# One kernel, four edits: gate logits with the weights held, the tables' products moved between engines, the mask's strips one step earlier, and one more way to build the attention's second factor

## The chip, the cores and the metric

The kernel runs on one core of one Trainium2 chip. The time is the device time of the whole program in microseconds (us), the median of three runs. Two kernels of this size can be told apart when they differ by about 0.3%.

## What is computed

A token matrix x of 4096 x 256 goes through two layers. Each layer is a graph attention over a 4096 x 4096 adjacency, added to x, and a mixture of experts of which each token takes its two best, added to x:

```python
e = leaky_relu(e_src[i] + e_dst[j]);  e = where(adj, e, -inf)
out = einsum('ijh,jhd->ihd', softmax(e), h)          # 4 heads of 64, then 8 heads of 32
x = x + elu(out)                                     # layer 0;  layer 1: x + out + bias
gate_logits = xn @ Wg + bg                           # 256 -> 8 experts
top_w, top_i = top_k(gate_logits, 2);  top_w = softmax(top_w)
y += top_w * (gelu(xn @ W1[e] + b1[e]) @ W2[e] + b2[e])   # hidden 1024, then 512
```

`xn` is the layer norm of x. All of it is float32 in the reference.

## The kernel before

The engines are TensorE (PE), VectorE (DVE), ScalarE (ACT), GpSimd (POOL) and SyncE (SP, which issues loads). Each layer runs four stages one after another, with a barrier between them; each engine's order in a stage is written out by hand, and waits on semaphores join them. The tags in the trace's names are L0p, L0a, L0g, L0e for layer 0 and L1p, L1a, L1g, L1e for layer 1.

- `project` (L0p, L1p) makes the attention's vectors. In layer 0 alone it also turns the adjacency into a transposed mask of bytes in 32 strips: PE transposes, DVE and ACT each move half of a strip from PSUM to the tile `MB` (`move`, L437 and L354), and ACT stores a group of four strips to DRAM (`store`, L344), as soon as both have moved it. The first 16 steps go with the 16 pairs of token tiles; the last 8 go with 8 units of work in which DVE makes `TM` (`rise`, L488), ACT casts it into `UV` (L391) and POOL or DVE takes the rest (`low`).
- `attention` (L1a) works on 4 blocks of 1024 rows, in each on 8 heads, in each on 16 tiles `t` of 256 columns. The softmax's exponential of a leaky sum is a sum of two products, so that only a step function of the scores is needed. ACT makes the step of one half of each tile with a sigmoid (L585), DVE that of the other half (L640), except in the tiles of `ON_ACT` = (7, 9, 11), where ACT makes both. DVE masks the result with a bitwise and into `M1` (L650). PE then does for each tile 16 pairs of matmuls: `M1` against both halves of `UV` (132 columns, L690) and the mask `MB` against the second half (66 columns, L692). At the fifth tile of a head ACT copies the finished head out of PSUM (`evacuate`, L572), and DVE combines it in 7 parts between its tiles 7 to 13. A head needs 13 steps and 16 masks of DVE, 19 sigmoids and one copy of ACT, and 512 matmuls of PE.
- `attention_split` (L0a) does the same for layer 0 with 128x2048 bytes at a time and, for every tile, a second factor `M0` = `M1` xor `MB` (L792), each with its own half of `UV` (L855: 130 columns, L862: 65).
- `residual_gate` (L0g, L1g) adds x, norms it and finds the experts' tokens. Its first half runs over 8 groups of 4 token tiles: DVE adds and takes the statistics, ACT norms (`norm`, L1027: 4 instructions), PE transposes 8 tiles of 128x128 (`turn`, L984), ACT copies them to `XT` (`copy`), and PE makes the logits (`logit`, L992) with each 128x128 tile of `XT` as the loaded weights and the 8 columns of `WG` streamed. All logits lie in one PSUM tile `pl`, which DVE reads when the last group is done (L1096). Its second half ranks the tokens and builds tables in 4 groups: DVE makes `AT` (L1142), `BB` (L1144) and `AA`'s second half (L1145), POOL makes `AA`'s first half (L974), and PE multiplies them (L1010); DVE reads the product at L1156.
- `experts` (L0e, L1e) runs the two matmuls of 71 tiles of tokens.

Of the kernel before, what the change touches and what calls it, by code (L numbers as in the profile page):

```python
# [1457 lines left out]
```

## Time and profile before

| | us |
|---|---|
| median of 3 runs | 2573.8 (2567.14 to 2575.07) |
| the profiled execution | 2565.43 |
| its span in the trace | 2563.6 |

The profiled execution took 1.8 us more than its span and 8.4 us less than the median. By time the stages are: L0p 0 to 141, L0a 142 to 657, L0g 657 to 760, L0e 761 to about 1300, L1p to 1423, L1a to 2168, L1g to 2268, L1e to 2563. Over the span the page gives PE 88% busy, DVE 72%, ACT 59% and POOL 16%. A row of a timeline has the start, the duration, the engine, the line, what is written and read, the count of instructions, and in brackets the idle time ahead and what ended it. A row of a window has its bounds and length, the busy time (and instructions) of PE, PE's weight loads, DVE, ACT and POOL, then PE's granted clock, the DMA share and GB/s. A clock of 1.00 is 2.4 GHz and 0.50 is 1.2 GHz, and values between are windows with both.

### The profile page before, as it was taken

How to read it: one execution, taken by the hardware profiler on the slowest of the kernel's cores; microseconds unless marked ns; L12 is line 12 of the kernel's file. 1: busy time of each engine (PE TensorE's matmuls, PEld its weight loads, DVE VectorE, ACT ScalarE, POOL GpSimd, SP SyncE). 2: the span in 40 equal slices, each digit the busy share in tenths (PEclk: the TensorE clock that was granted, in tenths of full speed). 3: DMA queues.
4: the chain of work that ended last, by engine and by line, in shares of the span. 5: the costliest groups of instructions: out<-in, count | busy, mean ns of one | idle time of the engine just before them, and what ended most of it. 6: DMA issues, size and time to landing. Idle time of an engine off the chain costs nothing. (4 is left out here: it accounts for less than half of the span.)

```text
span 2563.6 us, 87227 instructions
## 1 busy us (share of the span) xinstructions
PE 2246.5 (88%) x35514; PEld 2167.0 (85%) x35514; DVE 1850.9 (72%) x3000; ACT 1515.5 (59%) x1786; POOL 422.9 (16%) x337
## 2 busy tenths in 40 slices
PE   7579999999639999999953799999999997659998
PEld 6479999999638999999942799999999997659997
DVE  6779898989664444444448899899898997555554
ACT  5588888878502222112224899899999996413332
POOL 1200000000023333333200000000000000046675
PEclk9789999999659999999977899999999998569999
DMA  7731111110518222222242001102102001455443
GB/s 261 245 130 53 53 53 53 59 46 12 184 51 273 52 39 38 36 37 39 28 111 93 27 20 60 61 28 70 45 28 94 28 12 42 160 151 101 71 76 51
DMA packets 129160, 196.64 MB, mean 77 GB/s; under 512 B 22416, under 2 KB 82992, under 8 KB 128496
## 3 DMA queue, kind: packets, MB, share of 16 engines
q1 hardware_dynamic: 84176, 136.03, 16.1%
q0 software_dynamic: 27264, 37.82, 9.2%
q10 hardware_dynamic: 17312, 16.98, 1.9%
q8 instruction: 301, 4.93, 0.8%
q14 instruction: 107, 0.88, 0.1%
HBM read 136.32 MB, written 54.47 MB: 74 GB/s over the span
## 5 line engine op out<-in xcount | busy, mean ns | idle before, releaser
L690 PE MATMUL L1a_po<-L_UV,L1a_M 128*128 128x132 f16 x8192 | 725.8, 223 | 62.2 <-DVE L1a_M L650 55.3
L690 PEld LDWEIGHTS L1a_po<-L_UV,L1a_M 128*128 128x128 fp8e4 x8192 | 724.0, 98 | 62.8 <-issue 62.8
L692 PE MATMUL L1a_po<-L_UV,L_MB 128*128 128x66 f16 x8192 | 725.7, 194 | 0.0
L692 PEld LDWEIGHTS L1a_po<-L_UV,L_MB 128*128 128x128 fp8e4 x8192 | 722.3, 99 | 0.0
L585 ACT ACTIVATE L1a_SS<-L_SB,L_BIGD 128x1024 fp8e4<-128x1024 f32 x608 | 640.6, 1144 | 13.6 <-DVE L1a_M L650 12.9
L758 ACT ACTIVATE L0a_SS<-L_SB,L_BIGD 128x1024 fp8e4<-128x1024 f32 x384 | 412.3, 1143 | 77.6 <-DVE L0a_M L792 77.4
L650 DVE TENSOR_TENSOR L1a_M<-L1a_SS,L_MB 128x512 uint32<-128x512 uint32 x512 | 350.6, 685 | 50.7 <-PE L1a_po L692 29.1
L1305 ACT ACTIVATE L0e_GT<-L0e_HB 128x512 f32<-128x512 f32 x142 | 89.4, 630 | 406.1 <-DVE L0e_HB L1335 405.9
L640 DVE TENSOR_SCALAR L1a_SS<-L_SB,L_NEGD 128x1024 uint8<-128x1024 f32 x416 | 309.9, 746 | 6.0 <-issue 4.6
L862 PE MATMUL L0a_po<-L_UV,L0a_M 128*128 128x65 f16 x8192 | 278.4, 194 | 0.0
L855 PE MATMUL L0a_po<-L_UV,L0a_M 128*128 128x130 f16 x4096 | 256.3, 222 | 19.7 <-issue 10.2
L1258 PEld LDWEIGHTS L0e_p<-L0e_XT,L0e_WS 128*128 128x128 f32 x2272 | 266.8, 193 | 6.7 <-issue 2.4
L1258 PE MATMUL L0e_p<-L0e_XT,L0e_WS 128*128 128x128 f32 x2272 | 267.4, 277 | 2.8 <-DVE L0e_WS L1325 2.8
L862 PEld LDWEIGHTS L0a_po<-L_UV,L0a_M 128*128 128x128 fp8e4 x8192 | 269.1, 98 | 0.0
L1269 PE MATMUL L0e_py<-L0e_W,L0e_GT 128*128 x1136 | 256.8, 379 | 0.0
L855 PEld LDWEIGHTS L0a_po<-L_UV,L0a_M 128*128 128x128 fp8e4 x4096 | 237.4, 98 | 20.2 <-issue 20.2
L1269 PEld LDWEIGHTS L0e_py<-L0e_W,L0e_GT 128*128 128x128 f32 x1136 | 210.7, 190 | 25.5
L1344 DVE TENSOR_TENSOR L0e_YS<-L0e_py,L0e_B 128x256 f32<-128x256 f32 x71 | 30.1, 424 | 208.9 <-PE L0e_py L1269 208.9
L790 DVE TENSOR_TENSOR L0a_M<-L0a_SS,L_MB 128x1024 uint32<-128x1024 uint32 x128 | 156.4, 1222 | 28.6 <-PE L0a_po L862 23.6
L1227 POOL DMA_INDIRECT y_rows<-L0e_YS,all_IDX x71 | 118.7, 1671 | 322.1 <-DVE L0e_YS L1347 308.9
L1293 ACT ACTIVATE L1e_XT<-L1e_px,L1e_GB 128x128 f32<-128x128 f32 x142 | 57.2, 453 | 185.8 <-PE L1e_px L1246 184.0
L792 DVE TENSOR_TENSOR L0a_M<-L0a_M,L_MB 128x1024 uint32<-128x1024 uint32 x128 | 156.8, 1225 | 4.4
(318 smaller groups left out, 2697.0 us busy)
## 6 DMA issues: line engine op xcount, KB each, us to landing
L_MB<-mask_t SPq DMA_DIRECT2D x28, 1024.0 KB, 5.2
L_SB<-L_s_rows SPq DMA_DIRECT2D x48, 512.0 KB, 3.8
L0p_rows<-in_adj SPq DMA_DIRECT2D x32, 512.0 KB, 5.0
mask_t<-L_MB ACTq DMA_DIRECT2D x8, 2048.0 KB, 11.1
L0e_W<-in_L_ffn_W SPq DMA_DIRECT2D x16, 1024.0 KB
L1e_W<-in_L_ffn_W SPq DMA_DIRECT2D x16, 512.0 KB
L_OUT<-in_x SPq DMA_DIRECT2D x8, 512.0 KB, 6.8
L0g_Y<-in_x SPq DMA_DIRECT2D x8, 512.0 KB, 8.2
```

The costliest lines, as they stand in the source:

```text
L585: last = nc.scalar.activation(SS[:, u % NS, :].bitcast(F8).rearrange("p (i b) -> p b i", b=2)[:, b, :], SB[:, h % NSB, :], ACT.Sigmoid, bi ...
L640: nc.vector.tensor_scalar(SS[:, u % NS, :].rearrange("p (i b) -> p b i", b=2)[:, 1, :], SB[:, h % NSB, :], NEGD[:, 2 * t + 1, h:h + 1], fl ...
L650: nc.vector.tensor_tensor(M1[:, u % NM, :].bitcast(U32), SS[:, u % NS, :].bitcast(U32), MB[:, t, :].bitcast(U32), ALU.bitwise_and).then_in ...
L690: nc.tensor.matmul(o[:, 0:2 * W], m1[:, u % NM, q, bi, bj], uv, start=j == 0 and at == 0, stop=j == NT - 1, skip_group_check=True)
L692: last = nc.tensor.matmul(o[:, 2 * W:3 * W], mb[:, t, q, bi, bj], uv[:, W:2 * W], start=False, stop=j == NT - 1, skip_group_check=True)
L758: last = nc.scalar.activation(SS[:, q % NS, tt, :].bitcast(F8).rearrange("p (i b) -> p b i", b=2)[:, b, :], SB[:, h % NSB, :], ACT.Sigmoid ...
L790: nc.vector.tensor_tensor(M1[:, q % NM].bitcast(U32), SS[:, q % NS].bitcast(U32), mb, ALU.bitwise_and).then_inc(cut, 1)
L792: nc.vector.tensor_tensor(M0[:, q % NM].bitcast(U32), M1[:, q % NM].bitcast(U32), mb, ALU.bitwise_xor).then_inc(masked, 1)
L855: nc.tensor.matmul(sums[:, h % 2, a, bi, 0:2, :], m1[:, q % NM, tt, a, bi, bj], UV[:, h, j, 0:2, :], start=j == 0 and bi == 0, stop=j == N ...
L862: last = nc.tensor.matmul(sums[:, h % 2, a, bi, 2, :], m0[:, q % NM, tt, a, bi, bj], UV[:, h, j, 2 + part, :], start=False, stop=j == NT - ...
L1258: last = nc.tensor.matmul(p1[:, (s * HV + v) % 2, q, :], WS[:, s % 2, c, h:h + P], XT[:, s % 2, c, :], start=c == 0, stop=c == KC - 1)
L1269: last = nc.tensor.matmul(py[:, s % 2, 0:DM], GT[:, s % 2, h, :], w, start=h == 0, stop=h == HT - 1)
```

## The change

Three functions are edited, in four places.

1. `project`, layer 0: ACT and DVE do `move(T)` ahead of what they wait for after the token tiles, and every later `move` stands one unit earlier. The last move is done ahead of the last cast.
2. `attention`: tile 13 is added to `ON_ACT`, so that ACT makes 20 sigmoids and DVE 12 steps a head. For the tiles 7 and 11 (`CUT`) DVE also makes `M0` = `M1` xor `MB`; PE does 16 matmuls of 66 columns with `M1` and, at the start of the next tile, 16 of 66 columns with `M0` in place of the 16 pairs.
3. `residual_gate`, logits: the 8 columns of `WG` are the loaded weights and 512 columns of `XT` are streamed. The result is 8 partitions x 512 tokens, which ACT copies to `LT` (`row`), and which PE transposes back in 4 pieces (`back`) into `pl`.
4. `residual_gate`, tables: POOL does nothing. DVE makes `AA`'s first half and ACT its second.

```diff
             act.dma_start(s_rows.rearrange("h (t r) -> (h t) r", t=T), SR[:].rearrange("r m b -> r (m b)")).then_inc(s_stored, 16)
+            move(T)
             act.wait_ge(args, 1)
...
                 nc.scalar.copy(UV[:, h, :, 2 * g, 0:D], TM[:, n % 2]).then_inc(hi_done, 1)
-                move(T + n)
+                if n + 1 < NU:
+                    move(T + n + 1)
...
             nc.vector.tensor_reduce(MX[:, H:H + 1], MT[:], X, ALU.max).then_inc(maxes, 1)
+            move(T)
             dve.wait_ge(all_max, 1)
...
                 rise(n)
-                move(T + n - 1)
+                move(T + n)
                 if n % 2 or not strips:
                     low(n - 1)
-            move(T + NU - 1)
...
-    ON_ACT = (7, 9, 11)
+    ON_ACT = (7, 9, 11, 13)
+    CUT = (7, 11)
...
+                    if (t - NM) % U in CUT:
+                        dve.wait_ge(cut, ic + (NC + cuts(u - NM + 1)))
...
                     nc.vector.tensor_tensor(M1[:, u % NM, :].bitcast(U32), SS[:, u % NS, :].bitcast(U32), MB[:, t, :].bitcast(U32),
                                             ALU.bitwise_and).then_inc(masked, 1)
+                    if t in CUT:
+                        c = NC * h + CUT.index(t)
+                        dve.wait_ge(masked, iu + (C_MASKED + u + 1))
+                        dve.wait_ge(cut_summed, ic + (c + 1))
+                        nc.vector.tensor_tensor(M0[:, c % NM0, :].bitcast(U32), M1[:, u % NM, :].bitcast(U32), MB[:, t, :].bitcast(U32),
+                                                ALU.bitwise_xor).then_inc(cut, 1)
...
+                        if t - 1 in CUT:
+                            c = NC * h + CUT.index(t - 1)
+                            wait_apart(pe, tally, cut, ic + (NC + c + 1))
+                            for bj in range(2):
...
+                                for k in range(NI):
+                                    q, bi = divmod(k, 2)
+                                    last = nc.tensor.matmul(place(k)[:, 2 * W:3 * W], m0[:, c % NM0, q, bi, bj], uv[:, W:2 * W], start=False,
+                                                            stop=False, skip_group_check=True)
+                            last.then_inc(cut_summed, 1)
                         wait_apart(pe, tally, masked, iu + (C_MASKED + u + 1))
...
+                                if t in CUT:
+                                    last = nc.tensor.matmul(o[:, 0:W], m1[:, u % NM, q, bi, bj], uv[:, 0:W], start=False,
+                                                            stop=False, skip_group_check=True)
+                                    continue
...
-        @block.gpsimd
-        def _(pool):
...
-                pool.wait_ge(tiled, g + 1)
-                nc.gpsimd.tensor_tensor(AA[:, v, 0, :], AT[:, v, :], nth, ALU.mult).then_inc(counted, 1)
...
             def logit(g):
                 pe.wait_ge(xt_ready, g + 1)
+                if g >= 2:
+                    pe.wait_ge(lt_ready, g - 1)
+                for c in range(KC):
+                    last = nc.tensor.matmul(pr[0:E, g % 2, :], WG[:, c, :], XT[:, g % 2, c].rearrange("p r m -> p (r m)"), start=c == 0, stop=c == KC - 1)
+                last.then_inc(gated, 1)
+
+            def back(g):
+                pe.wait_ge(lt_ready, g + 1)
                 for i in range(R):
                     n = R * g + i
-                    for c in range(KC):
-                        last = nc.tensor.matmul(pl[:, n * E:(n + 1) * E], XT[:, g % 2, c, i, :], WG[:, c, :], start=c == 0, stop=c == KC - 1)
+                    last = nc.tensor.transpose(pl[:, n * E:(n + 1) * E], LT[:, g % 2, i * P:(i + 1) * P], ident[0:E, 0:E])
                 last.then_inc(logits, 1)
...
                 turn(g)
                 logit(g - 1)
+                if g >= 2:
+                    back(g - 2)
             logit(NG - 1)
+            back(NG - 2)
+            back(NG - 1)
...
+            def row(g):
+                act.wait_ge(gated, g + 1)
+                if g >= 2:
+                    act.wait_ge(logits, g - 1)
+                nc.scalar.copy(LT[:, g % 2, :], pr[0:E, g % 2, :]).then_inc(lt_ready, 1)
...
                 if g:
                     copy(g - 1)
+                if g >= 2:
+                    row(g - 2)
             copy(NG - 1)
+            row(NG - 2)
+            row(NG - 1)
             act.wait_ge(diff, 1)
             nc.scalar.activation(EE[:], DF[:], ACT.Exp).then_inc(ex, 1)
+            for g in range(G):
+                v = slice(g * GN, (g + 1) * GN)
+                act.wait_ge(tiled, g + 1)
+                nc.scalar.activation(AA[:, v, 1, :], AT[:, v, :], ACT.Copy, scale=own[:, 0:1]).then_inc(owned, 1)
...
-                nc.vector.tensor_scalar(AA[:, v, 1, :], AT[:, v, :], own[:, 0:1], None, ALU.mult).then_inc(spread, 1)
+                nc.vector.tensor_tensor(AA[:, v, 0, :], AT[:, v, :], nth, ALU.mult).then_inc(spread, 1)
```

The order of three engines shows where the edits stand. On DVE, in the first head of L1a, from the step of tile 6 on. Before (L640 is a step, L650 a mask):

```order
L640 TENSOR_SCALAR L1a_SS<-L1_SB,L1_NEGD 128x1024
L650 TENSOR_TENSOR L1a_M1<-L1a_SS,L1_MB 128x512 x2
L640 TENSOR_SCALAR L1a_SS<-L1_SB,L1_NEGD 128x1024
L650 TENSOR_TENSOR L1a_M1<-L1a_SS,L1_MB 128x512 x2
L640 TENSOR_SCALAR L1a_SS<-L1_SB,L1_NEGD 128x1024
L650 TENSOR_TENSOR L1a_M1<-L1a_SS,L1_MB 128x512 x2
L640 TENSOR_SCALAR L1a_SS<-L1_SB,L1_NEGD 128x1024
L650 TENSOR_TENSOR L1a_M1<-L1a_SS,L1_MB 128x512
L640 TENSOR_SCALAR L1a_SS<-L1_SB,L1_NEGD 128x1024
L650 TENSOR_TENSOR L1a_M1<-L1a_SS,L1_MB 128x512
```

And after (L654 is a step, L666 a mask, L672 the xor of a tile of `CUT`):

```order
L654 TENSOR_SCALAR L1a_SS<-L1_SB,L1_NEGD 128x1024
L666 TENSOR_TENSOR L1a_M1<-L1a_SS,L1_MB 128x512 x2
L654 TENSOR_SCALAR L1a_SS<-L1_SB,L1_NEGD 128x1024
L666 TENSOR_TENSOR L1a_M1<-L1a_SS,L1_MB 128x512
L672 TENSOR_TENSOR L1a_M0<-L1a_M1,L1_MB 128x512
L666 TENSOR_TENSOR L1a_M1<-L1a_SS,L1_MB 128x512
L654 TENSOR_SCALAR L1a_SS<-L1_SB,L1_NEGD 128x1024
L666 TENSOR_TENSOR L1a_M1<-L1a_SS,L1_MB 128x512 x2
L654 TENSOR_SCALAR L1a_SS<-L1_SB,L1_NEGD 128x1024
L666 TENSOR_TENSOR L1a_M1<-L1a_SS,L1_MB 128x512
L672 TENSOR_TENSOR L1a_M0<-L1a_M1,L1_MB 128x512
L666 TENSOR_TENSOR L1a_M1<-L1a_SS,L1_MB 128x512
```

An xor stands right behind the mask of tiles 7 and 11, the mask of the next tile right behind the xor, and the step of tile 13 is gone.

On PE, the first groups of L0g. Before (L984 transposes, L992 logits):

```order
L984 MATMUL L0g_pt<-all_ident,L0g_XR 128x128 x16
L992 MATMUL L0g_pl<-L0g_WG,L0g_XT 128x8 x8
L984 MATMUL L0g_pt<-all_ident,L0g_XR 128x128 x8
L992 MATMUL L0g_pl<-L0g_WG,L0g_XT 128x8 x8
L984 MATMUL L0g_pt<-all_ident,L0g_XR 128x128 x8
```

And after (L1019 transposes, L1027 logits, L1034 the transposes back):

```order
L1019 MATMUL L0g_pt<-all_ident,L0g_XR 128x128 x16
L1027 MATMUL L0g_pr<-L0g_XT,L0g_WG 8x512 x2
L1019 MATMUL L0g_pt<-all_ident,L0g_XR 128x128 x8
L1027 MATMUL L0g_pr<-L0g_XT,L0g_WG 8x512 x2
L1034 MATMUL L0g_pl<-all_ident,L0g_LT 128x8 x4
L1019 MATMUL L0g_pt<-all_ident,L0g_XR 128x128 x8
```

Eight matmuls a group became two, and four small transposes of the group before the last one joined them. On ACT, the end of L0p before (L391 the cast, L354 the moves, L344 a store):

```order
L391 CAST L_UV<-L0p_TM 128x32x64
L354 ACTIVATE L_MB<-L0p_pm 128x8x128 x2
L344 DMA mask_t<-L_MB 2048x1x1024
L391 CAST L_UV<-L0p_TM 128x32x64
L354 ACTIVATE L_MB<-L0p_pm 128x8x128 x2
L344 DMA mask_t<-L_MB 2048x1x1024
```

And after (L392 is the cast):

```order
L392 CAST L_UV<-L0p_TM 128x32x64
L354 ACTIVATE L_MB<-L0p_pm 128x8x128 x2
L344 DMA mask_t<-L_MB 2048x1x1024
L392 CAST L_UV<-L0p_TM 128x32x64
L354 ACTIVATE L_MB<-L0p_pm 128x8x128 x2
L392 CAST L_UV<-L0p_TM 128x32x64
L344 DMA mask_t<-L_MB 2048x1x1024
```

The last pair of moves now stands ahead of the last cast.

## Rows read from the trace of the kernel before

**Rows 1.** Windows in L1a, length, then busy us: block boundary; one plain head.
```profile
1788.00:1815.47 27.47, 23.77 (x507) 23.65 (x505) 21.27 (x37) 24.13 (x22) 0.00 (x0) 0.94 0.30 101
1843.60:1866.03 22.43, 22.43 (x517) 22.43 (x514) 21.27 (x37) 21.29 (x20) 0.00 (x0) 1.00 0.08 27
```

**Rows 2.** Groups by line in L1a: ACT's sigmoids; busy, mean ns, idle before.
```profile
L585 ACT ACTIVATE L1a_SS<-L_SB,L_BIGD 128x1024 fp8e4<-128x1024 f32 x608 | 640.6, 1144 | 13.6 <-DVE L1a_M L650 12.9
```

**Rows 3.** ACT's timeline at an evacuation inside layer 1's attention.
```profile
1866.03 1.48 ACT L572 COPY L1a_OE<-L1a_po 128x1584 f32<-128x1584 f32 x1 [1.14 <-PE L1a_po L692]
```

**Rows 4.** DVE's timeline in one head of layer 1's attention.
```profile
1844.07 0.68 DVE L650 TENSOR_TENSOR L1a_M<-L1a_SS,L_MB 128x512 uint32<-128x512 uint32 x1
1844.67 0.75 DVE L640 TENSOR_SCALAR L1a_SS<-L_SB,L_NEGD 128x1024 uint8<-128x1024 f32 x1
...
1851.38 0.69 DVE L650 TENSOR_TENSOR L1a_M<-L1a_SS,L_MB 128x512 uint32<-128x512 uint32 x1 [0.42 <-DVE L1a_R L609]
```

**Rows 5.** PE's timeline in attention of layer 0.
```profile
301.69 2.18 PE L862 MATMUL L0a_po<-L_UV,L0a_M 128*128 128x65 f16 x64
```

**Rows 6.** DVE's timeline at the start of layer 0's attention.
```profile
147.36 1.23 DVE L790 TENSOR_TENSOR L0a_M<-L0a_SS,L_MB 128x1024 uint32<-128x1024 uint32 x1 [3.12 <-issue]
148.62 1.23 DVE L792 TENSOR_TENSOR L0a_M<-L0a_M,L_MB 128x1024 uint32<-128x1024 uint32 x1
```

**Rows 7.** DVE's timeline at a block boundary of layer 1's attention.
```profile
1790.99 1.42 DVE L640 TENSOR_SCALAR L1a_SS<-L_SB,L_NEGD 128x1024 uint8<-128x1024 f32 x2 [2.29 <-issue]
```

**Rows 8.** L0g, first half: a window; timelines of ACT, PE and DVE.
```profile
685.00:690.00 5.00, 5.00 (x26) 5.00 (x25) 4.64 (x14) 3.23 (x6) 0.00 (x0) 0.50 0.66 229
...
702.93 2.07 ACT L1027 ACTIVATE L0g_XR<-L0g_Y,L0g_NB,L0g_RS 128x256 f32<-128x256 f32 x4
...
705.55 3.42 PE L992 MATMUL L0g_pl<-L0g_WG,L0g_XT 128*128 128x8 f32 x16
710.56 6.83 PE L992 MATMUL L0g_pl<-L0g_WG,L0g_XT 128*128 128x8 f32 x32
...
717.50 0.42 DVE L1096 TENSOR_TENSOR L0g_LG<-L0g_pl,L0g_BG 128x256 f32<-128x256 f32 x1 [17.00 <-PE L0g_pl L992]
```

**Rows 9.** ACT and DVE timelines at layer 1's logits.
```profile
2209.72 2.06 ACT L1027 ACTIVATE L1g_XR<-L1g_Y,L1g_NB,L1g_RS 128x256 f32<-128x256 f32 x4
...
2225.10 0.42 DVE L1096 TENSOR_TENSOR L1g_LG<-L1g_pl,L1g_BG 128x256 f32<-128x256 f32 x1 [19.43 <-PE L1g_pl L992]
```

**Rows 10.** Layer 1's experts: PE's timeline; then a window early in them.
```profile
2495.15 1.89 PE L1269 MATMUL L1e_py<-L1e_W,L1e_GT 128*128 x8
...
2276.00:2288.00 12.00, 9.72 (x41) 8.98 (x42) 2.96 (x5) 4.64 (x9) 3.04 (x4) 0.50 0.84 307
```

**Rows 11.** Windows in layer 1's projection and in layer 0's, where PE only transposes.
```profile
1330.00:1335.00 5.00, 3.70 (x19) 2.86 (x20) 4.86 (x13) 2.17 (x5) 0.00 (x0) 1.00 0.00 0
120.00:140.00 20.00, 12.40 (x102) 9.79 (x100) 13.53 (x11) 12.01 (x10) 7.88 (x2) 0.50 0.87 285
```

**Rows 12.** Tables of layer 0: timelines of DVE, POOL and PE.
```profile
743.79 1.33 DVE L1142 TENSOR_TENSOR L0g_AT<-all_slots,L0g_TP 128x1136 f16<-128x1136 f32 x1
745.26 4.22 DVE L1144 TENSOR_TENSOR L0g_BB<-all_places,L0g_TP 128x2048 f16<-128x2048 f16 x1
749.83 1.33 DVE L1142 TENSOR_TENSOR L0g_AT<-all_slots,L0g_TP 128x1136 f16<-128x1136 f32 x1
...
745.25 2.08 POOL L974 TENSOR_TENSOR L0g_AA<-L0g_AT,all_counters 128x1136 f16<-128x1136 f16 x1 [3.96 <-DVEq L1143]
...
756.00 2.08 PE L1010 MATMUL L0g_pq<-L0g_AA,L0g_BB 128*128 128x142 f16 x16 [3.97 <-DVE L0g_AA L1145]
```

**Rows 13.** DVE's timeline: the first BB of layer 1's tables.
```profile
2240.79 2.29 DVE L1144 TENSOR_TENSOR L1g_BB<-all_places,L1g_TP 128x2048 f16<-128x2048 f16 x1
```

**Rows 14.** Timelines of layer 0's projection: ACT's last cast; POOL's last.
```profile
135.28 1.90 ACT L391 CAST L_UV<-L0p_TM 128x2048 f16<-128x2048 f32 x1
...
137.26 3.81 POOL L258 TENSOR_TENSOR L_UV<-L0p_TM,L_UV 128x2048 f16<-128x2048 f32 x1 [8.57 <-ACT L_UV L391]
```

More of the change, by code:

```diff
@@ L526, in attention @@
     PARTS = 7
-    ON_ACT = (7, 9, 11)
+    ON_ACT = (7, 9, 11, 13)
+    CUT = (7, 11)
+    NC = len(CUT)
+    NM0 = 2
     K = U - len(ON_ACT)
@@ L532, in attention @@
         M1 = sb("M1", [P, NM, 2 * IB], U8)
+        M0 = sb("M0", [P, NM0, 2 * IB], U8)
         OE = sb("OE", [P, 2, NI, 3, 2, D1], F32)
@@ L538, in attention, with cuts @@
         po = ps("po", [P, 2, 4, 512], F32)
-        stepped_act, stepped_dve, summed, masked, evacuated, combined, parted = (sem(n) for n in
-            ("stepped_act", "stepped_dve", "summed", "masked", "evacuated", "combined", "parted"))
+        stepped_act, stepped_dve, summed, masked, evacuated, combined, parted, cut, cut_summed = (sem(n) for n in
+            ("stepped_act", "stepped_dve", "summed", "masked", "evacuated", "combined", "parted", "cut", "cut_summed"))
         C_SUM, C_MASKED, C_EV, C_COMB = U * H, U * NSB, 2, 2
+        def cuts(u):
+            h, t = divmod(u, U)
+            return NC * h + sum(x < t for x in CUT)
         block = ctx.enter_context(nc.Block())
@@ L559, in _ @@
                     wait_apart(sp, tally, summed, iu + (U * (H - 1) + 4 * (g + 1)))
+                    if any(t < 4 * (g + 1) for t in CUT):
+                        wait_apart(sp, tally, cut, ic + sum(t < 4 * (g + 1) for t in CUT))
                     if g:
@@ L600, in _ @@
             dve.sem_inc(combined, C_COMB)
+            dve.sem_inc(cut, NC)
             def combine(ip, ih, it, h, part):
@@ L687, in _ @@
                                 q, bi = divmod(k, 2)
-                                bank, at = divmod(k, PER)
-                                o = po[:, h % 2, bank, at * 3 * W:(at + 1) * 3 * W]
-                                nc.tensor.matmul(o[:, 0:2 * W], m1[:, u % NM, q, bi, bj], uv, start=j == 0 and at == 0,
+                                o = place(k)
+                                if t in CUT:
+                                    last = nc.tensor.matmul(o[:, 0:W], m1[:, u % NM, q, bi, bj], uv[:, 0:W], start=False,
+                                                            stop=False, skip_group_check=True)
+                                    continue
+                                nc.tensor.matmul(o[:, 0:2 * W], m1[:, u % NM, q, bi, bj], uv, start=j == 0 and k % PER == 0,
                                                  stop=j == NT - 1, skip_group_check=True)
@@ L892, in residual_gate @@
         BG = sb("BG", [P, E], F32)
+        LT = sb("LT", [E, 2, R * P], F32)
         LG = sb("LG", [P, NT, E], F32)
@@ L929, in residual_gate @@
         x_loaded = [sem(f"x_loaded{g}") for g in range(NG)]
-        w_loaded, exps, added, stats, std, scaled, normed, turned, xt_ready = (sem(n) for n in
-            ("w_loaded", "exps", "added", "stats", "std", "scaled", "normed", "turned", "xt_ready"))
-        stored, logits, chain, diff, ex, hot, weighed, ranked, spread, tiled, counted, listed = (sem(n) for n in
-            ("stored", "logits", "chain", "diff", "ex", "hot", "weighed", "ranked", "spread", "tiled", "counted", "listed"))
+        w_loaded, exps, added, stats, std, scaled, normed, turned, xt_ready, gated, lt_ready = (sem(n) for n in
+            ("w_loaded", "exps", "added", "stats", "std", "scaled", "normed", "turned", "xt_ready", "gated", "lt_ready"))
+        stored, logits, chain, diff, ex, hot, weighed, ranked, spread, tiled, owned, listed = (sem(n) for n in
+            ("stored", "logits", "chain", "diff", "ex", "hot", "weighed", "ranked", "spread", "tiled", "owned", "listed"))
         block = ctx.enter_context(nc.Block())
@@ L966, in _ @@
             sp.wait_ge(stored, 48 * NG + 32)
-        @block.gpsimd
-        def _(pool):
-            for g in range(G):
-                v = slice(g * GN, (g + 1) * GN)
-                nth = counters[:].rearrange("p n k -> p (n k)")[:, v].rearrange("p (v a) -> p v a", a=1).broadcast_to([P, GN, TILES])
-                pool.wait_ge(tiled, g + 1)
-                nc.gpsimd.tensor_tensor(AA[:, v, 0, :], AT[:, v, :], nth, ALU.mult).then_inc(counted, 1)
         @block.tensor
@@ L1007, in _ @@
                 pe.wait_ge(spread, g + 1)
-                pe.wait_ge(counted, g + 1)
+                pe.wait_ge(owned, g + 1)
                 for v in range(g * GN, (g + 1) * GN):
@@ L1033, in copy @@
                 if g >= 2:
-                    act.wait_ge(logits, g - 1)
+                    act.wait_ge(gated, g - 1)
                 if affine:
```

14 lines of the change are left out of this document (11 added, 3 removed).

## The prediction

> **What bounds the kernel now.** I read the busy shares first, then windows cut at the four edits, and in each the timelines of the engines that wait.
>
> In L1a PE is the bound. In a plain head it is busy 22.43 us of 22.43 at the full clock, with DVE at 21.27 and ACT at 21.29 [rows 1]; ACT's one wait is 1.14 us for PE at the evacuation [rows 3]. A block boundary stretches a head to 27.47 us, of which PE works 23.77. In the gates' first half PE is the bound at 1.2 GHz: 5.00 of 5 us busy, a group every 710.56 - 705.55 = 5.01 us, of which 3.42 are logits and the rest transposes [rows 8]. It runs behind ACT, whose last norm begins at 702.93, while DVE reads the logits at 717.50. Layer 1 is alike (2209.72, 2225.10) [rows 9]. In the tables DVE is the bound: a group every 749.83 - 743.79 = 6.04 us, 4.22 of it BB, which lies beside POOL's 2.08 [rows 12]; the same BB takes 2.29 where POOL has not begun [rows 13]. L0p ends with a chain of casts: ACT's at 135.28 and POOL's last, which ends at 141.07 [rows 14].
>
> **L0p: +0.7 (-4 to +3).** No work is added. The strips are moved and stored one unit earlier, but the exponentials and the first `rise` wait behind one more pair of moves. Two ACT moves are some 2 us and DVE's alike, so about 3 us at the start. This is won back at the end, where one move fewer stands behind the last cast; but the last cast now stands behind its moves. I put it at 136 instead of 135.28, so POOL ends at 141.8: +0.7. If the early stores free the later moves a unit sooner, -4; if nothing is won back, +3.
>
> **L1a: -8 (-23 to 0).** The 16 pairs of a cut tile now are 32 matmuls of about 66 columns. Layer 0 has 64 of 65 columns in 2.18 us, the last alone about .19, so (2.18 - .19)/63 = 31.6 ns each [rows 5]; a pair costs 63 ns against 22.43/256 = 87.6. Two tiles of 16 pairs in 32 heads are 1024 pairs, 24 ns each: PE is relieved of 24 us, .75 a head, to 21.7.
>
> DVE now holds the period. Its own work in a head is 21.27 + .42 that it always waits behind its own sum [rows 4], less three times .08 by which an operation's end lies beside the next one's start, 21.45. The step of tile 13 goes: .75 - .08 = .67. An xor must wait for its own mask, as in layer 0, where the second operation begins 1.26 us after the first of 1.23 [rows 6]: .68 + .03 = .71, twice. 21.45 - .67 + 1.43 = 22.2; if the two new semaphore waits cost .07 each, 22.4. ACT gets one more sigmoid, 1.144 less some .1 of overlap [rows 2]: 21.29 + 1.05 = 22.3, less the overlap of the wait that goes. Both are just under 22.43. I take 22.3 to 22.35, so .1 a head, 3 us in 32 heads.
>
> The boundaries cost 27.47 - 22.43 = 5.0 us each, three times. There PE loses 3.70 us of idle time and some at the lower clock. DVE's own stop there is 2.29 [rows 7]; a head of 22.2 with that stop alone would be 24.5, 3 us under 27.47. So between 0 and 9 us are caught up in all three, and I take 5. Together -8; -23 if DVE and ACT hid all (the floor of PE), and 0 if the xors cost what the cut saves.
>
> **Gate logits: -5 over both layers (-12.6 to +15.2).** A group's logits become 2 matmuls of 512 columns in float32. L1e has float32 passes of 256 columns at the full clock: eight in 1.89, the first .38, so .216 each [rows 10]; 512 columns in four passes are 8 x .216 = 1.73 at 2.4 GHz and 3.4 at 1.2, the same as before. The 8 transposes of a group take 5.01 - 3.42 = 1.6 at 1.2 GHz and half of that at 2.4, so the 4 back, with fewer rows each, add at most .8 to .9, or .4. So the edit wins only if PE's clock is high: 1.75 + .4 + .8 = 3.0 a group, below the supply of DVE, which is busy 4.64 of a group's 5 us; at the low clock 3.4 + .9 + 1.6 = 5.9 to 6.0 against 5.01.
>
> High: the end follows ACT's last norm. It ends at 702.93 + 2.07 = 705.0, and the added copies of 8x512 (ACT is busy 3.23 of 5 us, so they mostly fill its idle time) push it to about 705.6. Behind it come transposes .8, copy 1, logits 1.75, `row`, `back` and their waits, 6.2 us in all: the logits stand at 711.8, -5.7, and in layer 1 at 2218.2, -6.9. Low only in this tail, it is 11.3 us: 716.9 and 2223.3, -2.4 together. Low throughout, PE has .95 a group more than now: +7.6, twice +15.2.
> What the clock will do the rows leave open. In L1p PE runs at 1.00 with 3.70 of 5 us busy, on float32 matmuls of 272 columns and transposes; in L0p, with transposes alone, 12.40 of 20 us busy go at .50 [rows 11]; and L1e begins with .50 at 9.72 of 12 busy [rows 10]. The new logits resemble L1p's, so I lean to high in one of the two layers or late in both, -5.
> The Trainium skill (TensorE: Matmul & The Clock Gate, Part 4: PE-mode transpose) says that a transpose does not count as PE's being busy for the clock; the second row of L0p agrees. By that rule 2.5 of the new group's 5.9 us count for nothing, and the sum would have +15.2 here, not -5.
>
> **Tables: -9 over both layers (-15 to -6).** POOL's product goes, so BB falls from 4.22 to 2.29 (an interval of 2.21) [rows 13]. The tensor_scalar of .50 goes to ACT, where 1136 elements take some 1.25 us, by the sigmoid of 1024 in 1.144 [rows 2], beside BB. AA's first half comes to DVE: two 16-bit sources of 1136, one of them a repeated number. It lies between .50 (the tensor_scalar that goes) and 1.33 (AT, the same size with a repeated operand); it is nearest to AT, which has its form, 1.25 from start to start. A group is 1.48 + 2.21 + 1.25 = 4.94 against 6.04: -1.10, eight groups -8.8; at .50, -1.9 a group, -15. If ACT's product is late by .3, -6. Behind the last group PE's 16 matmuls of 2.08 (756.00) [rows 12] stay in the chain as before.
> The Trainium skill (VectorE: DVE Perf Modes, What auto-detection actually checks) has it that two sources go at two elements a cycle only if every tensor is 16-bit with step 1 or -1. The repeated operand has step 0, so that rule gives AT's 1.33 as well; by an all-16-bit reading it would be about .75, and the sum 4.6 us lower.
>
> **Sum.** +.7 - 8 - 5 - 8.8 = -21 on the span, 2563.6 to 2542.6. The profiled execution was 8.4 us under the median; on the median, 2573.8 - 21 = 2552.8, and I say 2552.5.
>
> **Rivals.**
> - *The clock stays low in both gates.* Logits +15 and not -5, so -1 in all: about 2573. For it, L0p's row at .50; against it, L1p's at 1.00.
> - *L1a gives nothing*, since DVE's 22.4 or ACT's 22.3 with their waits stay at PE's 22.43 and the boundaries are loaded by transfers, not by PE: -13, 2561. For it, the margins of .1 us; against it, that PE has .75 a head to spare. With L0p's gain or loss it is -10 to -17.
> - *Both clocks high and the product fast*: -12.6 - 15 - 8 = -35, down to 2540 with .1 a head less for L1a.
> - *Slower: ACT takes L1a over.* ACT has 22.3 of work, and if its wait of 1.14 at the evacuation stays, because PE still finishes a head late when the second halves of tile 11 push into tile 12, a head takes 22.34 + 1.04 = 23.4, +.95 a head, +30: in all +17, 2591. It decides from a wait of about .6 on, where the 13 us of the gates are used up. Against it: PE with .75 us of slack ends the head earlier, and ACT runs up to 4 tiles ahead.
> - *The edit of L0p loses*, +3, if the exponentials come late and nothing is won back: inside the range.
>
> **How the numbers follow.** The forecast (-12 to -30) .44; both clocks high or the product fast (-30 to -38) .14; L1a gives nothing (-8 to -17) .19; both clocks low (-1, within 7.7) .15; slower through ACT .08. The predicted time is the forecast's. The range runs from 2535 (2573.8 - 38, the gains' bounds) to 2574, which takes in the low clocks; .08 lie above and a little below. About 0.3% or 7.7 us is what a measurement can tell from no change: faster .77, same .15, slower .08.
>
> **What the changed profile would show.** L1a: a plain head of 22.3 with PE near 21.7 busy, no wait of ACT above .3 at the copy of the evacuation, the xors at .69. If a head is over 22.43, the term is wrong. Gates: PEclk above .50 in 685 to 715, and DVE's first read of the logits at 712 to 717; at 725 the low clock has won. Tables: groups of 4.94, BB at 2.29 and the new product at 1.33. L0p: the last POOL operation ends within 4 us of 141. I am wrong as a whole if ACT or PE's clock moves to a bound that I have taken as slack.

## The result: 0.4% faster, half of the forecast

| | median us | ratio to before (95% interval) |
|---|---|---|
| before | 2574.8 (20 runs) | |
| after | 2564.0 (20 runs) | 0.9959 (0.9952 to 0.9966) |

The kernel became 10.8 us faster; 21 were forecast. The profiled execution of before was a short one: its span is 2563.6 us, that of a second profile 2574.0, and the 10 us lie in the first two stages (L0g begins at 658.9 in the one, at 670.4 in the other). The stages behind these agree within half a microsecond, but for L1e, which is 1.4 us shorter in the second profile. So the stages are compared and not the spans:

| kernel | first step of L0a at | L0g begins at | L0g | L1a | L1g | ratio |
|---|---|---|---|---|---|---|
| before | 142.8 | 658.9 | 99.3 | 746.2 | 96.4 | |
| before_again | 148.4 | 670.4 | 99.3 | 746.6 | 96.4 | |
| after | 150.9 | 673.9 | 89.1 | 750.9 | 84.7 | 0.9959 |
| only_attention | 143.9 | 666.1 | 99.6 | 740.0 | 96.1 | 0.9971 |
| only_gates | 145.8 | 668.7 | 89.4 | 761.7 | 84.6 | 0.9983 |
| only_logits | 145.5 | 663.2 | 93.7 | 761.5 | 88.9 | 1.0000 |
| only_strips | 147.7 | 668.0 | 99.4 | 746.1 | 96.5 | 1.0018 |
| after_pad64 | 152.4 | 671.6 | 89.2 | 747.4 | 84.7 | 0.9927 |
| before_pad144 | 146.6 | 664.3 | 99.3 | 778.7 | 96.2 | 1.0136 |
| no_strips_pad64 | 146.1 | 665.2 | 89.4 | 746.3 | 84.5 | 0.9932 |
| after_gatepad64 | 150.9 | 667.1 | 89.3 | 740.0 | 84.7 | 0.9905 |
| no_strips_gatepad64 | 142.7 | 664.1 | 89.1 | 740.2 | 84.4 | 0.9889 |
| cut_only | 144.6 | 668.0 | 99.3 | 756.5 | 96.6 | 1.0039 |
| act_only | 143.8 | 665.0 | 99.3 | 747.1 | 96.3 | 1.0003 |

A gate is counted from its first operation to DVE's read of the tables' product, L1a from DVE's first step to the first operation of the gate behind it. The table alone says most: the gates gave 10.2 + 11.7 us, and L1a lost 4.7.

**The gates' logits.** Of the changed kernel: a window ahead of the first logits and one among them, PE's logits of the first group and of a later one, ACT's copy of a row tile, and DVE's first reads of the logits in both layers.

```profile
690.00:695.00 5.00, 2.17 (x11) 1.80 (x10) 4.67 (x15) 3.23 (x6) 0.00 (x0) 0.50 0.66 229
700.00:712.00 12.00, 9.01 (x44) 3.62 (x42) 11.24 (x33) 9.43 (x19) 0.00 (x0) 1.00 0.67 237
...
695.49 3.58 PE L1027 MATMUL L0g_pr<-L0g_XT,L0g_WG 128*8 128x512 f32 x4
...
703.97 1.88 PE L1027 MATMUL L0g_pr<-L0g_XT,L0g_WG 128*8 128x512 f32 x4
...
717.81 0.57 ACT L1094 COPY L0g_LT<-L0g_pr 8x512 f32<-8x512 f32 x1
...
726.66 0.42 DVE L1156 TENSOR_TENSOR L0g_LG<-L0g_pl,L0g_BG 128x256 f32<-128x256 f32 x1 [11.27 <-PE L0g_pl L1034]
...
2227.08 0.42 DVE L1156 TENSOR_TENSOR L1g_LG<-L1g_pl,L1g_BG 128x256 f32<-128x256 f32 x1 [12.00 <-PE L1g_pl L1034]
```

PE is at 1.2 GHz while it only transposes, and the first group's streamed matmuls still run at that clock (3.58 us for four). From the next group on they take 1.88 us, at 2.4 GHz, and in this window the clock stays there although PE now idles a quarter of the time. Against [rows 8, 9] DVE's read has come from 58.6 to 52.8 us behind the gate's start in layer 0, and from 55.8 to 48.4 in layer 1: -5.8 and -7.4.

**The tables.** DVE's `BB`, the product that it took from POOL, and the next `AT`; then ACT's product.

```profile
747.30 2.29 DVE L1205 TENSOR_TENSOR L0g_BB<-all_places,L0g_TP 128x2048 f16<-128x2048 f16 x1 [0.15 <-DVE L0g_AT L1203]
749.50 1.34 DVE L1206 TENSOR_TENSOR L0g_AA<-L0g_AT,all_counters 128x1136 f16<-128x1136 f16 x1
750.76 1.33 DVE L1203 TENSOR_TENSOR L0g_AT<-all_slots,L0g_TP 128x1136 f16<-128x1136 f32 x1
...
747.23 1.25 ACT L1113 ACTIVATE L0g_AA<-L0g_AT,all_own 128x1136 f16<-128x1136 f16 x1 [3.71 <-DVEq L1204]
```

`BB` takes 2.29 instead of 4.22, the new product 1.34, ACT's 1.25 beside `BB`. A group is 4.95 us against 6.04 [rows 12]; the stretch from the logits to the product's read is 36.3 us in both layers, 40.7 before: -8.7 in all.

**L1a, a plain head of a later block.** The window, ACT's 20 sigmoids between two evacuations, and DVE at a cut tile.

```profile
1850.72:1873.08 22.36, 22.04 (x515) 21.71 (x512) 21.68 (x38) 22.32 (x23) 0.00 (x0) 1.00 0.09 27
...
1852.08 21.09 ACT L598 ACTIVATE L1a_SS<-L_SB,L_BIGD 128x1024 fp8e4<-128x1024 f32 x20
...
1856.98 0.69 DVE L666 TENSOR_TENSOR L1a_M<-L1a_SS,L_MB 128x512 uint32<-128x512 uint32 x1
1857.80 0.69 DVE L672 TENSOR_TENSOR L1a_M<-L1a_M,L_MB 128x512 uint32<-128x512 uint32 x1
...
1859.81 0.69 DVE L666 TENSOR_TENSOR L1a_M<-L1a_SS,L_MB 128x512 uint32<-128x512 uint32 x1 [0.42 <-ACT L1a_SS L598]
```

PE has .3 us to spare, DVE .7, and ACT none: one copy and 20 sigmoids fill the head, 1.36 + 21.0 = 22.36. An xor begins .82 behind its mask's start, not .71. ACT's wait for PE [rows 3] is gone.

**L1a, a block boundary.** PE's loop in L1a runs once for each block, and at a boundary it returns to its start. Here is PE's first matmul behind the return at the second boundary, then the last one ahead of its next stop and the one behind it; below, the waits of the whole stage (us in total, times, longest), and last the first matmul behind the same return in before.

```profile
1800.03 0.22 PE L732 MATMUL L1a_po<-L_UV,L1a_M 128*128 128x132 f16 x1 [3.04 <-DVE L1a_M L666]
...
1800.99 0.22 PE L732 MATMUL L1a_po<-L_UV,L1a_M 128*128 128x132 f16 x1
1805.76 0.24 PE L734 MATMUL L1a_po<-L_UV,L_MB 128*128 128x66 f16 x1 [4.54 <-issue]
```

```profile
PE L1a_po L734 <- issue: 12.4, 3, 4.5
DVE L1a_M L666 <- PE L1a_po L734: 21.2, 18, 5.5
...
1796.86 0.22 PE L690 MATMUL L1a_po<-L_UV,L1a_M 128*128 128x132 f16 x1 [3.70 <-DVE L1a_M L650]
```

PE first waits 3.04 us, works through 23 matmuls, and then stops again for 4.54 us with nothing that it waits for. That happens three times, 12.4 us in all. In before PE stops only once at each boundary, ahead of its first matmul. The two heads around each later boundary take 25.6 + 27.4 us from evacuation to evacuation, 23.3 + 26.9 before.

### The profile page after: what moved, and what is told of

It is laid out like the page before. It is cut to its first block and busy times, and to the rows that moved or that the text cites. A ratio compares the mean times of both kernels' runs of the same rounds, so it can differ in the third digit from the quotient of the medians.

```text
span 2562.0 us, 87374 instructions
## 1 busy us (share of the span) xinstructions
PE 2213.5 (86%) x35386; PEld 2093.8 (82%) x35386; DVE 1858.8 (73%) x3032; ACT 1565.6 (61%) x1842; POOL 405.2 (16%) x329
## 3 DMA queue, kind: packets, MB, share of 16 engines
q8 instruction: 300, 4.92, 0.8%
## 5 line engine op out<-in xcount | busy, mean ns | idle before, releaser
L732 PE MATMUL L1a_po<-L_UV,L1a_M 128*128 128x132 f16 x7168 | 651.1, 223 | 69.4 <-DVE L1a_M L666 69.1
L732 PEld LDWEIGHTS L1a_po<-L_UV,L1a_M 128*128 128x128 fp8e4 x7168 | 635.2, 98 | 77.1 <-issue 72.5
L598 ACT ACTIVATE L1a_SS<-L_SB,L_BIGD 128x1024 fp8e4<-128x1024 f32 x640 | 675.8, 1144 | 23.1 <-DVE L1a_M L666 20.2
L734 PE MATMUL L1a_po<-L_UV,L_MB 128*128 128x66 f16 x7168 | 648.0, 194 | 12.4 <-issue 12.4
L734 PEld LDWEIGHTS L1a_po<-L_UV,L_MB 128*128 128x128 fp8e4 x7168 | 633.1, 99 | 12.9 <-issue 12.9
L800 ACT ACTIVATE L0a_SS<-L_SB,L_BIGD 128x1024 fp8e4<-128x1024 f32 x384 | 412.6, 1143 | 84.2 <-DVE L0a_M L834 84.1
L666 DVE TENSOR_TENSOR L1a_M<-L1a_SS,L_MB 128x512 uint32<-128x512 uint32 x512 | 348.8, 686 | 32.6 <-PE L1a_po L734 21.2
L1366 ACT ACTIVATE L0e_GT<-L0e_HB 128x512 f32<-128x512 f32 x142 | 89.4, 630 | 406.5 <-DVE L0e_HB L1396 406.3
L654 DVE TENSOR_SCALAR L1a_SS<-L_SB,L_NEGD 128x1024 uint8<-128x1024 f32 x384 | 286.6, 747 | 7.8 <-issue 6.2
L897 PE MATMUL L0a_po<-L_UV,L0a_M 128*128 128x130 f16 x4096 | 259.9, 223 | 25.6 <-DVE L0a_M L832 14.2
L904 PEld LDWEIGHTS L0a_po<-L_UV,L0a_M 128*128 128x128 fp8e4 x8192 | 271.5, 99 | 0.0
L897 PEld LDWEIGHTS L0a_po<-L_UV,L0a_M 128*128 128x128 fp8e4 x4096 | 240.9, 99 | 26.0 <-issue 26.0
L1278 POOL DMA_INDIRECT L1e_XS<-xn_rows,all_IDX x71 | 71.5, 1007 | 908.0 <-POOLq L71 886.7
L1278 POOL DMA_INDIRECT L0e_XS<-xn_rows,all_IDX x71 | 71.5, 1007 | 638.9 <-POOLq L71 617.6
```

What stands on the lines that cost most here:

```text
L598: last = nc.scalar.activation(SS[:, u % NS, :].bitcast(F8).rearrange("p (i b) -> p b i", b=2)[:, b, :], SB[:, h % NSB, :], ACT.Sigmoid, bi ...
L654: nc.vector.tensor_scalar(SS[:, u % NS, :].rearrange("p (i b) -> p b i", b=2)[:, 1, :], SB[:, h % NSB, :], NEGD[:, 2 * t + 1, h:h + 1], fl ...
L732: nc.tensor.matmul(o[:, 0:2 * W], m1[:, u % NM, q, bi, bj], uv, start=j == 0 and k % PER == 0, stop=j == NT - 1, skip_group_check=True)
L734: last = nc.tensor.matmul(o[:, 2 * W:3 * W], mb[:, t, q, bi, bj], uv[:, W:2 * W], start=False, stop=j == NT - 1, skip_group_check=True)
L800: last = nc.scalar.activation(SS[:, q % NS, tt, :].bitcast(F8).rearrange("p (i b) -> p b i", b=2)[:, b, :], SB[:, h % NSB, :], ACT.Sigmoid ...
L897: nc.tensor.matmul(sums[:, h % 2, a, bi, 0:2, :], m1[:, q % NM, tt, a, bi, bj], UV[:, h, j, 0:2, :], start=j == 0 and bi == 0, stop=j == N ...
```

## Experiments

The first four do one edit each, to see where the 10 us went.

**only_attention**
```diff
-    ON_ACT = (7, 9, 11)
+    ON_ACT = (7, 9, 11, 13)
+    CUT = (7, 11)
...
```


> The kernel before with the edit of layer 1's attention alone. Theory 1 (the block boundaries lose what the plain heads gain): the first block's heads take 22.2 us, those of the loop's blocks 22.4, and each of the three boundaries costs 2 to 3 us more than before, so the stage is 3 to 7 us longer and the kernel slower by about 0.2%. Theory 2 (as forecast): the stage is 8 us shorter, ratio 0.997.

Measured: 2563.1 us, ratio 0.9971 (0.9961 to 0.9981). L1a is 740.0 us, 6.2 shorter: theory 1 fell. Heads of the first block take 22.23 us, of the others 22.41; the boundaries' heads take 25.4, then twice 49.9 for two, where before has 27.5 and 50.3. The attention's edit alone does most of what was forecast for it. What lengthened L1a in the changed kernel came from elsewhere.

**only_gates**
```diff
+                    last = nc.tensor.matmul(pr[0:E, g % 2, :], WG[:, c, :], XT[:, g % 2, c].rearrange("p r m -> p (r m)"), start=c == 0, stop=c == KC - 1)
...
-                nc.vector.tensor_scalar(AA[:, v, 1, :], AT[:, v, :], own[:, 0:1], None, ALU.mult).then_inc(spread, 1)
+                nc.vector.tensor_tensor(AA[:, v, 0, :], AT[:, v, :], nth, ALU.mult).then_inc(spread, 1)
```


> The kernel before with the edits of the gates alone, logits and tables. Theory 1 (the gates gave 22 us in the changed kernel and the rest of it lost 11): 20 to 23 us shorter, ratio 0.9915. Theory 2 (as forecast, -14): ratio 0.9946.

Measured: 2565.2 us, ratio 0.9983 (0.9970 to 0.9996). The gates are 21.7 us shorter, as in the changed kernel, and yet the kernel gains only 4 (6 by the medians): L1a, not a line of which was touched, takes 761.7 us, 15.5 more. PE at its second boundary:

```profile
1804.07 0.22 PE L690 MATMUL L1a_po<-L_UV,L1a_M 128*128 128x132 f16 x1 [3.20 <-issue]
...
1809.72 0.21 PE L692 MATMUL L1a_po<-L_UV,L_MB 128*128 128x66 f16 x1 [4.47 <-issue]
```

The same two stops, again 23 matmuls apart.

**only_strips**
```diff
             act.dma_start(s_rows.rearrange("h (t r) -> (h t) r", t=T), SR[:].rearrange("r m b -> r (m b)")).then_inc(s_stored, 16)
+            move(T)
             act.wait_ge(args, 1)
...
+                if n + 1 < NU:
+                    move(T + n + 1)
```


> The kernel before with the strips' order of layer 0's projection alone. Theory 1 (it is where another part of the loss comes from): the last POOL operation of the projection ends 2 us later, and attention of layer 0 is up to 7 us longer than its 516. Theory 2: within 1 us of before, and the longer start and the longer attention of layer 0 in the changed kernel's trace are the spread from run to run.

Measured: 2575.8 us, ratio 1.0018 (1.0006 to 1.0030), a loss of 4 to 5 us. ACT between its copy of the sums and the exponentials, and the same in before; then its moves of the second half that stand behind a wait for a store, and its last cast:

```profile
77.01 0.43 ACT L380 COPY L0p_SR<-L0p_pt 64x128 f32<-64x128 f32 x2 [3.05 <-PE L0p_pt L316]
...
78.81 1.02 ACT L354 ACTIVATE L_MB<-L0p_pm 128x1024 uint16<-128x1024 uint16 x1 [1.37 <-DMA mask_t<-L_MB]
81.56 1.02 ACT L354 ACTIVATE L_MB<-L0p_pm 128x1024 uint16<-128x1024 uint16 x1 [1.73 <-PE L0p_pm L271]
...
83.89 0.31 ACT L385 ACTIVATE L0p_EX<-L0p_Z 128x128 f32<-128x128 f32 x1
```

```profile
79.08 0.43 ACT L380 COPY L0p_SR<-L0p_pt 64x128 f32<-64x128 f32 x2 [3.04 <-PE L0p_pt L316]
...
81.39 0.31 ACT L384 ACTIVATE L0p_EX<-L0p_Z 128x128 f32<-128x128 f32 x1
```

```profile
115.48 1.02 ACT L354 ACTIVATE L_MB<-L0p_pm 128x1024 uint16<-128x1024 uint16 x1 [5.51 <-DMA mask_t<-L_MB]
...
131.75 1.02 ACT L354 ACTIVATE L_MB<-L0p_pm 128x1024 uint16<-128x1024 uint16 x1 [6.18 <-DMA mask_t<-L_MB]
...
140.35 1.90 ACT L392 CAST L_UV<-L0p_TM 128x2048 f16<-128x2048 f32 x1
```

The halves of `MB` come free only when the store of two groups before has landed. Most of the loss lies at the start: the pair of moves that now stands ahead of the exponentials waits 1.37 us for a store and 1.73 for PE, and the exponentials come 6.9 us behind the copy, not 2.3. Over all profiles this stretch is 2.3 us without the strips' edit and 5.6 to 6.9 with it. Later a move that is tried a unit earlier waits 5.5 and 6.2 us for a store, where before it waited at most 1.7; but other waits shrink, and from the first cast to the last it is 52.7 us here, 50.2 and 54.7 in the two profiles of before. The last cast begins at 140.35, in the first profile of before at 135.28 [rows 14], in the second at 140.8.

**only_logits**
```diff
-                        last = nc.tensor.matmul(pl[:, n * E:(n + 1) * E], XT[:, g % 2, c, i, :], WG[:, c, :], start=c == 0, stop=c == KC - 1)
+                    last = nc.tensor.transpose(pl[:, n * E:(n + 1) * E], LT[:, g % 2, i * P:(i + 1) * P], ident[0:E, 0:E])
...
```


> The kernel before with the gates' logits edit alone; the tables stay as before, with GpSimd's product. Theory 1 (the clock is high in the gates once 512 columns are streamed): DVE's first read of the logits 5.8 and 7.4 us nearer to the stage's start, -13 in all, ratio 0.995. Theory 2 (forecast): -5, ratio 0.998; the tables would then have given 17 of the 22 us, not 9.

Measured: 2570.8 us, ratio 1.0000 (0.9991 to 1.0009). The gates are 5.6 and 7.5 us shorter: theory 1's 13. L1a takes 761.5. The logits' edit, which changes PE's instructions ahead of L1a, is enough to lengthen it; the tables' edit is not needed.

In the three kernels with the logits edit so far PE stops a second time exactly 23 matmuls behind each return of the loop, in the three without it never. The logits' edit makes PE's program in L0g shorter, so that the loop's code stands elsewhere. The next runs move it and nothing else.

**after_pad64**
```diff
+            for _ in range(64):
+                pe.sem_inc(tally, 1)
             mb = MB[:].bitcast(F8).rearrange("p t (q m bi bj) -> p t q bi bj m", bi=2, bj=2, m=P)
...
             with pe.Fori(0, NB) as ib:
```


> The changed kernel with 64 empty semaphore increments of PE ahead of the block loop of layer 1's attention, in a stretch in which PE waits 51 us anyway; they only shift the place of the loop's code. Theory 1 (the loss is PE's code loading: in all kernels with the logits edit PE stops a second time for 3.6 to 4.6 us exactly 23 pairs' matmuls behind each return of the loop, in none of the others): the second stop goes at all three boundaries, the stage falls from 751 to 740, ratio to before 0.992 instead of 0.996. Theory 2 (the boundaries are lengthened by the mask's loads or by chance): nothing changes, 0.996.

Measured: 2556.2 us, ratio 0.9927 (0.9914 to 0.9941). The second stop is gone at all three boundaries. L1a fell only to 747.4, since the 64 instructions are not free where they stand: they delay the stage's start. PE's first matmul of L1a:

```profile
1436.24 0.27 PE L734 MATMUL L1a_po<-L_UV,L1a_M 128*128 128x132 f16 x1 [58.81 <-issue]
```

It comes 10.3 us behind the stage's start instead of 3.1: 7.2 us for 64 increments, .11 each.

**before_pad144**
```diff
+            for _ in range(144):
+                pe.sem_inc(tally, 1)
```


> The kernel before with 144 such empty instructions at the same place and nothing else. Theory 1: the loop's code comes to stand about where it stands in the changed kernel, a second stop of PE of about 4 us appears at the boundaries, and the stage grows from 746 to some 760: ratio 1.005. If the place was reckoned wrong by more than some 40 instructions, no stop appears. Theory 2: ratio 1.000.

Measured: 2609.6 us, ratio 1.0136 (1.0121 to 1.0152); L1a takes 778.7. The stop that before never had is there, 18 matmuls behind the return of the loop, at all three boundaries:

```profile
1826.97 0.22 PE L692 MATMUL L1a_po<-L_UV,L1a_M 128*128 128x132 f16 x1 [3.34 <-ACT L1a_OE L572]
...
1833.53 0.27 PE L692 MATMUL L1a_po<-L_UV,L1a_M 128*128 128x132 f16 x1 [5.61 <-issue]
```

Of the 32 us some 18 are the 144 increments ahead of the first matmul, which the expectation had left out (the first evacuation comes 46.3 us behind the stage's start, not 28.5); 14 or 15 are the stops.

**no_strips_pad64** (after_pad64 without the strips' edit)
```diff
-            move(T)
             act.wait_ge(args, 1)
```


> The changed kernel with the strips' order of before, and with the 64 empty instructions. Theory 1: the strips cost 5 us and the code's place 11, so this is the best of all: ratio 0.990. Theory 2: 0.996 as the changed kernel.

Measured: 2557.8 us, ratio 0.9932 (0.9918 to 0.9945). Its profile has L0p 6 us shorter than after_pad64's, but the medians are not apart; this pair settles nothing on the strips.

**before_again** (before, unchanged)

> The kernel before once more, for a second profile. Theory 1: the stages are as in its first profile within 1 us, apart from layer 0's attention, where the kernels measured so far stand between 516 and 523 us; a second profile of 520 or more would mean that this spread is no effect of the edits.

Measured: one run of 2575.8 us. L0a from its first step to the gate takes 522.0 us against 516.1 in the first profile, so the 516 to 523 of the other kernels can't be put down to the edits; L0p varies by as much.

**after_gatepad64**
```diff
             nc.tensor.matmul(pr[:, 1, 0:E * NT], ones[:], cn, start=True, stop=True).then_inc(ranked, 1)
+            for _ in range(64 if elu else 0):
+                pe.sem_inc(shift, 1)
```


> The changed kernel with the 64 empty instructions of PE in the gate of layer 0, where PE waits for the tables, instead of right ahead of the loop, where in after_pad64 they delayed PE's first matmul by 7 us. Theory 1: no second stop at the boundaries as there, and the 7 us come back: attention of layer 1 in 740 us, ratio to before 0.990. Theory 2 (the 7 us were the start's own wait): as after_pad64, 0.9927.

Measured: 2550.6 us, ratio 0.9905 (0.9889 to 0.9922); L1a takes 740.0, as in the kernel with the attention's edit alone. DVE's wait for PE in the whole stage, PE's first matmul 3.1 us behind the stage's start, and its first one behind the second return, with no stop after it:

```profile
DVE L1a_M L666 <- PE L1a_po L734: 10.9, 15, 2.8
...
1424.44 0.27 PE L732 MATMUL L1a_po<-L_UV,L1a_M 128*128 128x132 f16 x1 [51.57 <-DVE L1a_M L666]
...
1790.99 0.22 PE L732 MATMUL L1a_po<-L_UV,L1a_M 128*128 128x132 f16 x1 [3.91 <-issue]
```

DVE waits 10.9 us for PE in the stage, 21.2 in the changed kernel. So 11 of the missing microseconds were the place of the loop's code.

**no_strips_gatepad64** (after_gatepad64 without the strips' edit)

> The same without the strips' edit. Theory 1 (the strips' order costs 5 us, since the last cast and POOL's last operation now stand behind moves that wait for a store to land): ratio 0.988, some 5 us under after_gatepad64. Theory 2 (it costs nothing, as the pair with pads before the loop would have it): the same as after_gatepad64 within 2 us.

Measured: 2545.6 us, ratio 0.9889 (0.9872 to 0.9905), 5 us under after_gatepad64 by the medians; the two intervals overlap from 0.9889 to 0.9905. It is the fastest kernel here. Over all profiles L0a begins at 142.7 to 148.4 us without the strips' edit (ten profiles, mean 145.0) and at 147.7 to 152.4 with it (four, mean 150.5). So two of the three pairs put the strips' edit at 4 to 5 us, and the third shows nothing.

**cut_only**
```diff
-    ON_ACT = (7, 9, 11, 13)
+    ON_ACT = (7, 9, 11)
     CUT = (7, 11)
```


> The kernel before with the xors and the cut tiles of layer 1's attention, but with three tiles on ACT. DVE then has a step of .67 us a head more than in the changed kernel: theory 1 (DVE and ACT are both at the period there): heads of 22.9 us in all blocks, the stage 10 to 15 us longer than before, ratio 1.005. Theory 2 (ACT alone sets the period of the changed kernel, DVE has room): heads of 22.4 or less.

Measured: 2582.7 us, ratio 1.0039 (1.0023 to 1.0055). Two evacuations in a row:

```profile
1855.19 1.46 ACT L583 COPY L1a_OE<-L1a_po 128x1584 f32<-128x1584 f32 x1
1878.26 1.47 ACT L583 COPY L1a_OE<-L1a_po 128x1584 f32<-128x1584 f32 x1
```

A head takes 22.7 us in the first block and 23.07 in the later ones: the period has grown with DVE's work, and without the fourth tile on ACT the xors lose 10 us.

**act_only**
```diff
-    ON_ACT = (7, 9, 11)
+    ON_ACT = (7, 9, 11, 13)
```


> The kernel before with the fourth tile on ACT in layer 1's attention and no cut tile. Theory 1 (PE holds the period at 22.43 and more room on DVE brings nothing in a head): heads of 22.43, boundaries as before, ratio 1.000. Theory 2 (the relief of DVE is what shortens the boundaries in the kernel with the attention's edit alone, 24.0 us against 27.0 for the head behind one): the stage 6 us shorter, ratio 0.9975.

Measured: 2575.0 us, ratio 1.0003 (0.9994 to 1.0012).

```profile
1850.40 1.48 ACT L572 COPY L1a_OE<-L1a_po 128x1584 f32<-128x1584 f32 x1
1872.83 1.49 ACT L572 COPY L1a_OE<-L1a_po 128x1584 f32<-128x1584 f32 x1
```

22.43 a head and L1a in 747.1: PE holds the period, and the relief of DVE does not shorten the boundaries. Theory 1 held; neither half of the attention's edit is worth anything without the other.

## Why the prediction was wrong

Wrong was the size: -10.8 us for -21. By its own steps, with what the stages of the traces give:

| term | forecast | measured |
|---|---|---|
| L0p, strips | +0.7 | +5 (4 to 5 in two pairs of three) |
| L1a, its own edit | -8 | -6.2 (only_attention) |
| L1a, from the logits' edit | none | +10.9 (750.9 against 740.0) |
| logits, both layers | -5 | -13.2 |
| tables, both layers | -8.8 | -8.7 |
| sum | -21 | -12.2 |

- **The sum failed by a term it did not have.** It took the stages as independent, since a barrier stands between them, and so put the effect of the gates' edit on L1a at nothing. The logits' edit lengthened L1a by 10.9 us by way of PE's code. The runs with nothing but empty instructions show it from both sides: 64 take the stops away from the changed kernel, 144 put them into before. Why PE stops there is read from the transfers of the instructions themselves, queue q8: of the whole changed kernel, and of its second stop at the second boundary, 1801 to 1806 us.

```profile
q8 instruction: 300, 4.92, 0.8%
...
q8 instruction: 1, 0.02, 1.3%
```

 300 packets make 4.92 MB, 16 KB each, and 138 of them fall in L1a, 34 or 35 a block. A loop's body of L1a has 4096 matmuls with their weight loads, far more than one packet holds, and is loaded anew behind each return. The one packet of the second line runs from 1803.30 to 1804.36, inside the stop, and PE goes on at 1805.76. In all twelve second stops of the four kernels that have them such a packet begins inside the stop and ends 1.3 to 1.5 us before PE goes on. Where the return lands near the end of such a piece, PE has work for 23 matmuls, 1.2 us, and then stands until the next piece is in.

 The Trainium skill (Advanced Engine Details and Errata, ISA Cache) says that a cache line for instructions is 16 KB, 256 instructions. By that rule the changed kernel's loop began, as an estimate, some 50 instructions before the end of a line (23 matmuls with their weight loads are 46). The trace agrees with it in the size of the packets and in the place of the stop, as a count shows.

 The logits' edit takes 122 instructions out of PE's program in L0g (256 matmuls and weight loads became 128, and 6 waits came in); in pieces of 256 that is the same place as 134 more. The 144 empty instructions are 10 more than that, five matmuls with their weight loads, and the stop came five matmuls earlier, at 18 and not 23. No other shift was tried to find where a stop begins and ends.
- **L1a's own term** was right in sign and nearly in size. The 6.2 are 1.4 us from the first block's heads (22.23 instead of 22.43), 1.0 ahead of the first evacuation, 2.8 from the three boundaries (taken as 5), .5 from the last head and .4 from the 18 plain heads of the later blocks, which stayed at 22.41. The bound was named half right: both DVE and ACT were put just under PE, but it is ACT that now holds the period, with no wait left, and not DVE. The xor was mis-sized, .82 and not .71 behind its mask; it cost nothing while ACT held the period. The rival in which ACT keeps its wait of 1.14 did not come.
- **L0p** was mis-sized, and beyond its range. Both halves of the step were off. The start was put at about 3 us and costs 3.3 to 4.6, since the pair of moves ahead of the exponentials also waits for PE and, in three of four profiles, for a store to land. `store` was in the code and its landing of 11.1 us on the page. And nothing of note was won back: behind the last cast it is .2 us, and between the casts the later moves only wait longer for a store.
- **The logits** were mis-sized by a mean between two clocks. The case that I had as the other end, 2.4 GHz in both layers at -12.6, came: -13.2. That hid part of the miss: with the logits at the forecast -5 the measured terms would add up to -4. The trace of the gates has 0.50 while only transposes run and 1.00 from the second group of streamed matmuls on, with 1.5 us of a group's 3.4 still transposes (1.09 and .41). The Trainium skill (TensorE: Matmul & The Clock Gate, Part 4: PE-mode transpose) says that a transpose does not count as PE's being busy in the same way; the first stretch agrees with it, but the +15.2 that the prediction drew from it did not come.
- **The tables** came as forecast: 4.95 a group for 4.94, the product at AT's price. The Trainium skill (VectorE: DVE Perf Modes, What auto-detection actually checks) lets an operation with two sources take the faster mode only if every tensor is 16-bit with step 1 or -1. The repeated operand has step 0, and the trace agrees: 1.34, as `AT` takes 1.33.
- **The basis** was a profile 9 us short of the median of 20 runs. It did not change the sum, but whoever compares spans takes the luck of one run for an effect of the edit.

## What to carry to other kernels

Where an engine's loop body is long, whatever changes that engine's program ahead of the loop moves the loop's code, and can add or remove microseconds at each return in a stage that the edit never touched. So compare stages one by one, look for an engine that stops with nothing that it waits for a fixed number of instructions behind the return, and shift the code with empty instructions where that engine idles anyway. And before work is moved ahead in a chain, ask what the moved piece itself waits for, and what now stands behind it.

## What the runs showed of the hardware

- PE stood 2.9 to 4.2 us at each return of L1a's loop, in all kernels, and 3.5 to 5.6 us more 18 or 23 matmuls behind it in the four kernels with a second stop. In each second stop a 16 KB packet of instructions was under way.
- A separate semaphore increment on PE took .11 us (64 in 7.2); 144 put the first evacuation back by 17.8, .12 each.
- The granted clock was 1.00 with PE busy 9.01 of 12 us, where 512 columns are streamed; before it was 0.50 with PE busy 5.00 of 5 on 8-column matmuls and transposes [rows 8]. A busy PE was no sign of a high clock here.
